# Rounding the third piece of the FFN's weights behind the scan, not inside it

## The edit

Piece 2 (the third) was rounded by VectorE between the scans of states 11 and 12, its magnitude written by ScalarE near state 9.7. Now VectorE rounds it behind the scan, in the place that piece 3 had, and ScalarE writes its magnitude in the place that piece 3's had, behind the last decays. Piece 3 moves behind khat on VectorE and, with its magnitude, behind the squares of x1 on ScalarE, where piece 4's was; piece 4's magnitude moves behind the table load, where piece 5's was, and piece 5's behind the second Silu. The PSUM banks of magnitudes and of the last two gate and up tiles change accordingly, and one wait of TensorE goes.

```diff
--- before.py
+++ after.py
@@ -66,13 +66,13 @@
 GU_PIECES, DN_PIECES = GU_N // QP, DN_N // QP
 PIECES = [(f"wgu{i * QP // QW}", i * QP) for i in range(GU_PIECES)] + [("wdn", i * QP) for i in range(DN_PIECES)]
 QUANT = len(PIECES)
-V_PIECES = 2, 1, 3, 4, 5
+V_PIECES = 1, 2, 3, 4, 5
 G_PIECES = [i for i in range(QUANT) if i not in V_PIECES]
 
 MAG, MAG_MIN = 2.0 ** 20 - 4, 1.5 * 2.0 ** 14
 MAGS = 4
 
-MAG_BANK = {2: 5, 1: 7, 3: 5, 4: 7, 5: 5}
+MAG_BANK = {1: 7, 2: 5, 3: 7, 4: 5, 5: 7}
 
 
 SMALL = 4.158883083359672
@@ -265,7 +265,7 @@
 
         def magnitude_of(piece):
 
-            return (0, 2, 6, 1, 3, 7, 8, 4, 5).index(piece) + 1
+            return (0, 6, 1, 2, 7, 8, 3, 4, 5).index(piece) + 1
 
         def out_of(piece):
             return (sem["q_out_v"], V_PIECES.index(piece) + 1) if piece in V_PIECES else (sem["q_out"], G_PIECES.index(piece) + 1)
@@ -290,7 +290,7 @@
         VAR1 = 2
 
         VB = 1, 3
-        GU = 2, 6, 0, 4, 7, 5
+        GU = 2, 6, 0, 4, 5, 7
         DN = 1, 3
         X2C = 0, 4
 
@@ -516,15 +516,15 @@
                 yield T["y"] + 2
                 squared_now(X1C, sq, "sq1", "x1c")
 
-                a.wait_ge(sem["q_out_v"], 2)
-                magnitude(4)
+                a.wait_ge(sem["q_out_v"], 1)
+                magnitude(3)
                 a.wait_ge(sem["var1"], 1)
                 a.activation(lnv[:, :], ps[:, VAR1, 0:P], ACT.Ln, bias=con[:, K_LN:K_LN + 1]).then_inc(sem["ln"], 1)
                 a.wait_ge(sem["ln"], 1)
                 a.activation(rr[:, :], lnv[:, :], ACT.Exp, scale=-0.5).then_inc(sem["r1"], 1)
                 a.preload_act_table_set("silu_and_others")
-                a.wait_ge(sem["q_out_v"], 3)
-                magnitude(5)
+                a.wait_ge(sem["q_out_v"], 2)
+                magnitude(4)
                 for m in range(MF):
                     a.wait_ge(sem["gu"], m + 1)
                     a.activation(fth[:, m, :], ps[:, GU[m], 0:P], ACT.Silu, scale=vec[:, V_GS + m:V_GS + m + 1]).then_inc(sem["g_silu"], 1)
@@ -534,6 +534,8 @@
                         a.wait_ge(sem["v_ps"], 2)
                         a.activation(vst[:, :, :, 0:HD], ps[:, VB[0], :].rearrange("p (t h c) -> p t h c", t=T2, h=H), ACT.Copy).then_inc(sem["vst"], 1)
                     if m == 1:
+                        a.wait_ge(sem["q_out_v"], 3)
+                        magnitude(5)
                         a.activation(vst[:, 1, :, HD:], ps[:, VB[1], 0:D].rearrange("p (h c) -> p h c", h=H), ACT.Copy).then_inc(sem["vst"], 1)
                     if m == 2:
                         scale(dstg[:, :], con[:, K_DS:K_DS + K2], tg[:, 2:3])
@@ -648,10 +650,6 @@
             def magnitudes():
                 def at(n):
                     return T["scan"] + T["d"] * n - 0.9
-                yield at(9.7)
-
-                a.wait_ge(sem["dbu0"], 2)
-                magnitude(2)
                 yield at(12.3)
                 magnitude(6)
                 yield at(NS + 0.2)
@@ -662,7 +660,7 @@
                 yield at(NS + 0.6)
 
                 a.wait_ge(sem["kln"], 1)
-                magnitude(3)
+                magnitude(2)
                 yield at(NS + 0.9)
                 magnitude(7)
                 magnitude(8)
@@ -779,13 +777,14 @@
                 for e in range(2):
                     v.scalar_tensor_tensor(yo[:, e, :], ps[:, YB, e * P:e * P + P], tg[:, 0:1], zg[:, e, :], ALU.mult, ALU.mult).then_inc(sem["yz"], 1)
                 rounded(1)
-                rounded(3)
+                rounded(2)
                 v.wait_ge(sem["r1"], 1)
                 v.wait_ge(sem["x1c"], 2)
                 for k in range(K2):
                     v.tensor_tensor(xn[:, k, :], ps[:, X1C[k], 0:P], rr[:, :], ALU.mult).then_inc(sem["xn"], 1)
                 v.wait_ge(sem["krstd"], 1)
                 v.tensor_tensor(flat(khat[:, :, :]), ps[:, KB, :], flat(kr[:, :, :]), ALU.mult).then_inc(sem["khat"], 1)
+                rounded(3)
                 rounded(4)
 
                 def hidden(m):
@@ -911,11 +910,7 @@
                 v.wait_ge(sem["q_sum_v"], k + 1)
                 v.scalar_tensor_tensor(r, m, MAG_MIN, r, ALU.max, ALU.subtract).then_inc(sem["q_out_v"], 1)
 
-            def pieces():
-                yield T["scan"] + T["d"] * 11 + 0.1
-                rounded(2)
-
-            together(main(), pieces())
+            together(main())
 
         @block.tensor
         def _(pe):
@@ -1222,8 +1217,6 @@
                 pe.matmul(ps[:, KB, :], cCM, flat(kraw), start=True, stop=True).then_inc(sem["kc"], 1)
                 yield T["scan"] + T["d"] * 14.5
                 pe.wait_ge(sem["ksq"], 1)
-
-                pe.wait_ge(sem["q_out_v"], 1)
                 pe.matmul(ps[:, KC, :], cBD, flat(ksq), start=True, stop=True).then_inc(sem["kvar"], 1)
 
             together(main(), keys())
```

## The program it belongs to

```python
def _quantized_matmul(x, w, scale):
    wq = w.astype(jnp.float8_e4m3fn).astype(x.dtype)
    return jnp.einsum('bsi,io->bso', x, wq) * scale

# first step, per state n: state = state * exp(dt * A) + dt * u * B ; y += state * C
x = x + jnp.tanh(g_xattn[0]) * scan(ctx_1024, _layernorm(x))
h = _layernorm(x)
gate = silu(_quantized_matmul(h, gate_w, gate_scale))      # 256 -> 768
up = _quantized_matmul(h, up_w, up_scale)
x = x + jnp.tanh(g_ffn[0]) * _quantized_matmul(gate * up, down_w, down_scale)
```

## The kernel as it stood

| | before |
|---|---|
| median of 3 runs | 102.69 us (101.63 to 103.36) |
| profiled execution, its own time | 101.39 us |
| its span (slowest core; all 98.8 to 99.5) | 99.5 us |
| granted TensorE clock, all cores | 0.999 to 1.0 |
| PE busy | 91.2 us (92%) |
| ACT busy | 60.6 us (61%) |
| DVE busy | 58.6 us (59%) |
| POOL busy | 50.8 us (51%) |

### One profiled run, no edit

One profiled execution on the slowest core, in us unless ns is written; L12 is line 12 of the kernel. 1 busy time (PEld: TensorE's weight loads), 2 busy tenths in 40 slices (PEclk: granted clock), 3 DMA queues, 4 the chain that ended last, 5 costly groups with the idle time before them and its releaser, 6 DMA issues.

```text
span 99.3 us, 1952 instructions; the slowest of 8 cores (98.8 to 99.5 us)
## 1 busy us (share of the span) xinstructions
PE 91.2 (92%) x722; PEld 75.8 (76%) x722; DVE 58.6 (59%) x119; ACT 60.6 (61%) x147; POOL 50.8 (51%) x68
## 2 busy tenths in 40 slices
PE   5999998899999999789999899867999999999980
PEld 4777776688988997578999899556998656777860
DVE  1008489999997999499942604792295584302110
ACT  0517998999999999659854337016856424415400
POOL 7100799998999859899999770810000200000000
PEclk9999999999999999999999999999999999999999
DMA  2979922699999999960000000000000000000001
GB/s 49 301 194 316 307 107 73 212 342 276 310 327 313 330 330 322 364 226 12 0 0 0 7 0 0 0 0 7 0 7 0 0 0 0 0 0 0 0 0 53
DMA packets 2936, 11.87 MB, mean 119 GB/s; under 512 B 344, under 2 KB 872, under 8 KB 2544
## 3 DMA queue, kind: packets, MB, share of 16 engines
q1 hardware_dynamic: 2624, 11.41, 36.4%
q10 hardware_dynamic: 304, 0.35, 1.1%
HBM read 11.62 MB, written 0.14 MB: 118 GB/s over the span
## 4 chain that ended last, share of the span: by engine, by line
PE 66%; POOL 17%; DVE 6%; issue 5%; ACT 3%; DVEq 0%; POOLq 0%
PE ps L1203 12%; PE ps L1191 6%; POOL diag L418 6%; PE ps L1044 6%; PE ps L925 5%; PE ps L1035 4%; PE ps L1137 4%; PE ps L1016 4%; POOL pb L375 4%; PE ps L1062 3%; PE ps L1125 2%; DVE mxf L822 2%; PE ps L1144 2%; POOL sp_m L364 2%; PE ps L1094 2%
## 5 line engine op out<-in xcount | busy, mean ns | idle before, releaser
L768 DVE TENSOR_TENSOR_SCAN hb<-dA,ps 128x512 f32<-128x512 f32 x15 | 17.5, 1208 | 1.2 <-PE ps L1016 0.6
L1016 PEld LDWEIGHTS ps<-diag,duT 128*128 128x128 f32 x96 | 12.2, 192 | 1.6 <-ACT duT L609 0.7
L605 ACT ACTIVATE dA<-dt_sb,negA 128x255 f32<-128x255 f32 x30 | 13.1, 500 | 0.2 <-DVE hb L768 0.2
L1203 PE MATMUL ps<-w13s,bT 128*128 128x352 f32 (+1 forms) x40 | 13.0, 465 | 0.0
L1016 PE MATMUL ps<-diag,duT 128*128 128x128 f32 x96 | 12.4, 276 | 0.5 <-ACT duT L609 0.5
L375 POOL TENSOR_TENSOR pb<-hb,csb 128x256 f32<-128x256 f32 x15 | 10.7, 734 | 1.5 <-DVE hb L768 1.4
L1203 PEld LDWEIGHTS ps<-w13s,bT 128*128 128x128 f32 x40 | 7.2, 190 | 3.6 <-DVE xmean L899 0.5
L339 POOL TENSOR_SCALAR mags<-mags 128x512 f32<-128x512 f32 x4 | 6.0, 1488 | 7.6 <-ACT mags L638 7.6
L1035 PE MATMUL ps<-pb,cst 128*128 128x256 f32 x32 | 9.4, 387 | 0.0
L589 ACT ACTIVATE raw_gu<-ps,r 128x176 f32<-128x176 f32 x10 | 4.1, 407 | 7.9 <-PE ps L1203 7.9
L876 DVE SCALAR_TENSOR_TENSOR csb<-ps,rt,raw_gu 128x176 f32<-128x176 f32 x8 | 3.1, 398 | 7.3 <-ACT raw_gu L589 7.3
(11 more groups left out here) (232 smaller groups left out, 200.3 us busy)
## 6 DMA issues: line engine op xcount, KB each, us to landing
w13s<-in_w SPq DMA_DIRECT2D x2, 1764.0 KB, 18.5
w2s<-in_w SPq DMA_DIRECT2D x1, 1792.0 KB, 25.1
raw_gu<-in_w_gu SPq DMA_DIRECT2D x3, 512.0 KB, 9.1
raw_dn<-in_w_dn SPq DMA_DIRECT2D x1, 768.0 KB, 10.7
csb<-c_rows SPq DMA_DIRECT2D x1, 704.0 KB, 7.6
wo<-in_w_o SPq DMA_DIRECT2D x1, 512.0 KB, 11.6
con<-in_cons SPq DMA_DIRECT2D x1, 406.0 KB, 9.2
csb<-c_rows SPq DMA_DIRECT2D x1, 320.0 KB, 5.7
```

The costliest lines, as they stand in the source:

```text
L605: a.activation(dA[:, n % 3, e, 1:L], dt_sb[:, e, 1:L], ACT.Exp, scale=negA[:, e, n:n + 1]).then_inc(sem["dA"], 1)
L768: v.tensor_tensor_scan(flat(hb[:, n % 3]), flat(dA[:, n % 3]), ps[:, input_bank(n), :], 0.0, ALU.mult, ALU.add).then_inc(sem["h"], 1)
L1016: mm = pe.matmul(to, duT[:, t, e * P:e * P + P], diag[:, t, DIAG.index(n), :], start=True, stop=True)
L1203: mm = pe.matmul(ps[:, GB[g % NG], 0:w], bT[:, k, :], w13s[:, k, o:o + w], start=(k == 0), stop=(k == K2 - 1))
```

## Expected

The prediction took TensorE to bound the kernel where the change removes work: -0.1 us before yo and +0.3 us for the late piece 5 gave +0.2 us on 102.69, so 102.9 us, range 101.8 to 103.7.

## Timing with the edit

The edit cost 0.86% of the run time.

| | before | after |
|---|---|---|
| median (runs of the comparison) | 101.70 us (12) | 102.62 us (12) |
| ratio after / before | | 1.0086, 95% interval 1.0056 to 1.0116 |
| yo to x2, eight cores of a profiled execution | 12.04 to 12.05 us | 12.53 to 12.55 us |
| first scan to yo, eight cores | 23.41 to 23.84 us | 23.32 to 23.71 us |
| x2 to bT, cores at full clock | 21.8 us | 21.8 us |

What follows compares the result with a forecast made beforehand.

Steps and rivals of the forecast that it cites:

- The scan gains at most 0.1 us without the rounding, as TensorE bounds it: Scan before yo: without the 1.35 us rounding VectorE only waits longer, about 2.6 us, for TensorE; at most 0.1 us gained.
- Only piece 5 is late, ready at 50.8 us: Gate and up tiles: pieces 3 and 4 are ready before TensorE wants them; piece 5 ends at 50.8 us, wanted at 50.6.
- Late by 0.2 to 0.3 us, so +0.3: Last gate and up tile: TensorE gets piece 5 late by 0.2 to 0.3 us, counted as +0.3 us.
- The hidden products, in a bunch, do not hold the down projection: Behind the roundings: hidden products run in a bunch, but the down projection needs them one by one and later; no cost counted.
- The magnitudes: ScalarE's magnitudes: no cost in the sum; only the slower case had later ones, piece 5's behind two Silus adding about 0.7 us.
- The way to slower of the forecast: Behind the scan: later magnitudes and bunched hidden products keep 1.35 us on the path, piece 5's magnitude adds 0.7: 104.8 us.
- The sum: Whole kernel: -0.1 us before yo and +0.3 us for piece 5 give +0.2 us on 102.69 us.

## Looking back

### Why the prediction was right on the path and short on the size

The main cause of the slowdown: the rounding that was moved is free inside the scan and not free behind it. There VectorE's queue (xn, khat, pieces 3 and 4, the first hidden product, piece 5) sets when the last gate and up tile may start, and TensorE waits; on every core the stretch from yo (the gated output of the scan) to x2 (x behind the FFN), both on VectorE, grew from 12.04 to 12.54 us. That is 0.50 us of a measured 0.9.

- **The scan gains at most 0.1 us without the rounding, as TensorE bounds it.** Right, and it is nothing: TensorE was busy for all of 33.6 to 39 us before and after, and the first scan to yo took 23.41 to 23.84 us before and 23.32 to 23.71 after. VectorE's wait ahead of yo grew from 1.28 to 2.35 us (about 2.6 was forecast). With the rounding of piece 3 behind the scan cut to 16 of 512 columns, so that there was none in the scan and little more behind it, the kernel took 0.9995 of the time before (0.9953 to 1.0038).
- **Only piece 5 is late, ready at 50.8 us.** Right: it was ready at 50.81. Two more operations of 128x512 added to the kernel before in the same place, with everything else left, made the same wait (12.67 us from yo to x2), and the first hidden product moved behind piece 5 gave back its 0.26 us in full (12.28 us).
- **Late by 0.2 to 0.3 us, so +0.3.** This is the term that was mis-sized: it cost 0.50 us. The forecast asked when the last tile's first matmul was due, 50.6 us. But the late piece is the weight operand, and it is due when the tile's first weight load is, which otherwise runs under the matmuls of the tile before: the loads of the five other tiles ended at 50.43 us, and the next began at 50.85, 0.42 us late, where the matmuls show 0.23 us of idle time. The other 0.08 us goes to the start behind the gap. Told by the matmuls, the tile began 0.26 us late (50.85 against 51.51 - 5.52 / 6 = 50.59) and then took 1.16 us in place of 0.92. With the loads 0.16 us late (the first hidden product behind piece 5) the stretch was 0.24 us longer than 12.04, and with 0.55 us (one piece rounded twice in the kernel before) 0.62 us. The Trainium skill, "TensorE: Matmul & The Clock Gate", section "Step-by-step: what each phase is for", says that the next tile's weights load while this tile's matmul runs; by that rule the trace agrees, with 5.52 us for six tiles in stream and 1.16 us for one that could not use it.
- **The hidden products, in a bunch, do not hold the down projection.** Right: with five of six in a bunch the stretch was 12.28 us, shorter than the 12.54 with four in a bunch.
- **The magnitudes.** The forecast counted none, and in the changed kernel none is waited for: piece 5's, feared to add 0.7 us, was written by 48.89 us, 0.50 us before VectorE came to it. Piece 4's, now behind the table load, is hidden behind the rounding of piece 3; with that cut short VectorE waited 0.54 us for it, and the stretch stayed 0.10 us longer than before. The way to slower of the forecast, the whole 1.35 us and this 0.7 on the path, did not come; on 102.69 us they add up to 104.7, not 104.8.
- **The sum.** +0.2 us was forecast, and the ratio says +0.9 (0.6 to 1.2). The time, 102.62 us, lay in the range of 101.8 to 103.7 largely because the base moved: 102.69 us in three runs, 101.70 in twelve. That is luck: on the base of twelve the same sum gives 101.9 us, 0.7 under what was measured.
- **The remaining 0.4 us** are not settled. A second comparison gave 1.003 (0.9985 to 1.0076), so part may be scatter of the slowest of eight cores, which reach yo up to 2 us apart. A second part is likely, not shown: TensorE's granted clock fell to 0.50 for about 3.5 us, behind the one-column matmuls ahead of the attention scores, on 38% of the cores with the change and on 18% without, and a fallen core loses 0.9 us there. With these matmuls widened the fall was gone from this place in both kernels, and the slowest cores' spans differed by 0.49 us (0.2 to 0.8). The fallen cores had mostly reached yo early (the eight in the profiled executions had it at 40.2 to 41.5 us, where others had it up to 42.3), so only a part of the 0.9 us reaches the slowest core: by the estimate from the clocks on record 0.3 us before, and 0.55 in the first comparison of the change. That would make 0.25 of the 0.4 us. Why more cores fall with the change stays open.

### What to carry to other kernels

Work on an engine with slack costs nothing where it stands and can cost its overhang elsewhere: before moving it, list when each consumer wants each product in the new place, and go on to the last one. A stationary operand is due when its weight load is, ahead of its matmul, so read the idle time of the weight loads as well as that of the matmuls. Where eight cores scatter by a microsecond, the length of one stage on every core tells 0.1 us that the end-to-end time cannot.

### What the runs showed of the hardware

- The granted clock fell while TensorE's row was nearly full: busy 1.00 of 1.00 us in 61 to 62 and 0.74 in 62 to 63, behind 16 matmuls of one column (1.84 us from 58.78 us) and 4 more of one column at 61.69. Made 128 columns wide, the 16 took 1.95 us, and over the runs compared no core of 160 had a mean clock under 0.99, against 102 of 408 in the two kernels with narrow ones; the clock then stayed at 1.00 even through two microseconds of which TensorE was busy for 1.36. So a busy share read from a trace did not tell whether the clock would hold. The Trainium skill, "TensorE: Matmul & The Clock Gate", section "What's actually happening", has the gate set by how busy the engine has been recently, with 1.2 GHz after idling; these rows agree on the two levels, but here there was no idle time above 0.3 us in the 4 us before the fall, and the measurement decides.
- The fall comes on some cores and not on others of the same execution: with the change, core 2 fell and core 1 did not, with 12.55 and 12.54 us from yo to x2 behind them.
- The clock can fall in another place too: to 0.50 at 9 to 13 us on one core of the changed kernel (span 101.4 us, yo at 43.5), and at 10 to 14 us on one core with the widened matmuls (span 102.0 us).
- Matmuls of one column, each with a weight load of its own, were hardly cheaper than wide ones: 0.105 us each at 1 column (1.68 us of the chain for 16), and with all 16 at 128 columns the stretch around them took 0.08 us more.
